# The state output of an SSM and MoE block made token by token, with the gate folded into its weights

## The chip, the cores and the metric
The kernel runs on one core of one Trainium2 chip. Times are microseconds of device time of that core, and lower is better. TensorE (PE in the profile) does the matmuls and transposes, its weight loads are listed as PEld, VectorE is DVE, ScalarE is ACT, GpSimd is POOL, and SyncE (SP) issues most transfers.

## What is computed
Sixteen sequences of 256 tokens, 128 values a token, go through one block of two halves. Each has a scale, a shift and a gate (`ga`, `gb`) for each sequence, made from a small matrix `c`.

```python
mod = (silu(c) @ wmod)                      # per sequence: sa, ca, ga, sb, cb, gb
ga = sign(ga) * max(|ga|, 0.25)             # gb alike
h = layernorm(x) * (1 + ca) + sa
# first half, a state space layer over the tokens of a sequence
B = h @ WB.T + bB;  Delta = softplus(h @ Wd.T + bd);  dA = exp(A * Delta)
Ct = shifted cumprod(dA);  s = cumsum((dA - 1) / (A + EPS) * B / (Ct + EPS))
y = Ct * (Ct * s)                           # tokens x 64
x = x + ga * (y @ Wo.T + bo)                # the output that the change is about
# second half, 64 experts of 64 units, of which each token takes 8, and a shared one
h = layernorm(x) * (1 + cb) + sb
x = x + gb * (shared(h) + routed(h))
```

## The kernel before
The tokens are worked on in G = 8 groups of two sequences (512 tokens, TL = 4 tiles of 128). All weights of the experts stay in SBUF, split into a high and a low part (`up_hi`, `up_lo`, `down_hi`, `down_lo`), so that a float32 product is made of three faster ones. A group's experts are NC = 33 chunks of 128 hidden units: chunk 0 is the shared expert, 1 to 32 are pairs of experts.

Each engine runs its own list of steps, written out by hand. A *turn* of the loop is a group: step j of it issues on TensorE the three `up` matmuls of chunk j + 6 and the three `down` matmuls of chunk j (L1576, L1577, L1580, then L1590, L1591, L1593, 512 columns each). ScalarE applies SiLU to the result in PSUM (L533) and rounds the weighted product to `g_hi` (L545), VectorE weighs it into `g_ring` (L993), and GpSimd makes the remainder `g_lo` (L422), for which the third `down` matmul waits. Turn 0 and the last are written out, the turns between are a hardware loop. Between chunks each engine does pieces of the state half of the next groups, at steps given by the tables `PE_NEXT`, `ACT_NEXT`, `DVE_NEXT` (group g + 1) and `..._AHEAD` (group g + 2).

The pieces that the change touches, in the order of a group: `state_out` on GpSimd makes `y_sb` (states on the partitions: 64 of the first sequence, 64 of the second; tokens along the row). `state_out` on TensorE (step 4, L1499) keeps the transposed weights `Wo_T` stationary and streams 256 tokens of each sequence, once for each half of the partitions, into banks `Q_ps` and `T_ps`: the result has the 128 values on the partitions. `gate1` on ScalarE (step 4, L452) multiplies by the gate and adds `BOGA`, which is gate times `bo`, into `uT`. `residual1` on TensorE (step 5, L1438) transposes the four tiles of `uT` back to tokens on the partitions, into `Q_ps`, and `residual1` on VectorE (step 5, L880) adds them to `x_sb`. Then come the moments of the second layer norm (L887), `normalise2`, `norm2` and the router. `norm1` on TensorE (step 8) transposes the group after next into `T_ps`.

The first group goes through all this alone, ahead of the loop, in a hand-made interleaving in which VectorE computes the decays of groups 0 and 1 (L811, L812, L816 are the decay of group 1, which needs `rates(1)` of ScalarE, L482). Meanwhile the weights arrive: ScalarE rounds each piece (`split` for W_up, L607; `split_down` for W_down, L600, out of four buffers `stage` that must first be free) and GpSimd makes the low parts (L393, L405). TensorE fills idle time with transposes of the identity (L1530), partly tied to marks of VectorE's chain (`pulse`). PSUM has eight banks: four `up_ps`, `V_ps` (VectorE's), `down_ps`, `T_ps`, `Q_ps`.

## Time and profile before
| | |
|---|---|
| median of 3 runs | 459.62 us (459.34 to 459.88) |
| the profiled execution's own time | 458.6 us |
| its span, first to last instruction | 456.8 us |
| mean granted TensorE clock | 0.987 of full speed |
| busy: TensorE, VectorE, ScalarE, GpSimd | 442.0, 378.2, 370.5, 361.6 us |
| busy time of TensorE's weight loads | 355.0 us |

The span is what the profiler saw of the program's instructions; the time of the execution includes a little around it. Busy is the time in which an engine has at least one instruction in flight. A matmul's recorded duration (0.39 us for 512 columns) is longer than the distance to the next one (0.23), since they are pipelined: distances between starts tell what an instruction costs. A granted clock of 1.0 is 2.4 GHz, 0.5 is 1.2 GHz.

### The profile page before, as it was taken

What the parts mean: (1) busy time and instruction counts of PE and PEld (TensorE: products, weight loads), DVE (VectorE), ACT (ScalarE), POOL (GpSimd) and SP (SyncE); (2) the same over time, 40 slices, a digit from 0 to 9 for tenths busy, and PEclk for the clock granted to TensorE, in tenths of its full rate; (3) what the DMA queues carried; (4) which work ended last, traced back from release to release, by engine and by line L of the source; (5) the groups of instructions that cost most, each with busy time, mean ns of one, the idle gap of its engine ahead of it and who ended that gap; (6) DMA issues with size and microseconds to landing.
All of it is one profiled execution on the core that took longest, in us unless ns stands there. A gap on an engine that the chain in (4) does not pass through costs nothing.

```text
span 456.8 us, 9416 instructions
## 1 busy us (share of the span) xinstructions
PE 442.0 (97%) x2141; PEld 355.0 (78%) x2141; DVE 378.2 (83%) x1142; ACT 370.5 (81%) x742; POOL 361.6 (79%) x293
## 2 busy tenths in 40 slices
PE   8958899999999999999999999999999999999996
PEld 7747678877887878877887878877887878878884
DVE  6879878999889997999889988999889976845551
ACT  2735389878998889878988889878988889888884
POOL 2675187888878897888878797988879798879995
PEclk8898999999999999999999999999999999999999
DMA  7890397549753787549662976459662986379840
GB/s 176 189 249 3 79 213 195 149 123 243 186 168 88 206 199 208 142 111 242 190 176 65 235 195 190 138 136 240 164 184 64 246 234 179 98 196 242 222 112 23
DMA packets 45417, 76.50 MB, mean 167 GB/s; under 512 B 14528, under 2 KB 29136, under 8 KB 45392
## 3 DMA queue, kind: packets, MB, share of 16 engines
q1 hardware_dynamic: 42448, 75.42, 64.0%
q10 hardware_dynamic: 2944, 0.80, 0.8%
q8 instruction: 9, 0.15, 0.2%
q14 instruction: 16, 0.13, 0.1%
HBM read 73.05 MB, written 3.15 MB: 167 GB/s over the span
## 4 chain that ended last, share of the span: by engine, by line
PE 89%; DVE 6%; issue 1%; ACT 1%; DMA 1%; POOL 1%; POOLq 0%; DVEq 0%; ACTq 0%; SPq 0%
PE down_ps L1590 13%; PE down_ps L1593 13%; PE down_ps L1591 13%; PE up_ps L1576 12%; PE up_ps L1580 12%; PE up_ps L1577 12%; PE T_ps L1438 2%; PE Q_ps L1516 1%; PE up_ps L1530 1%; PE T_ps L1463 1%; PE Q_ps L1499 1%; PE Q_ps L1438 1%; DMA x_sb<-in_L_attn_x 1%; POOL g_lo L422 1%; PE T_ps L1564 1%
## 5 line engine op out<-in xcount | busy, mean ns | idle before, releaser
L422 POOL TENSOR_TENSOR g_lo<-g_ring,g_hi 128x512 fp32r<-128x512 f32 x256 | 329.2, 1312 | 64.5 <-ACT g_hi L545 62.1
L993 DVE TENSOR_TENSOR g_ring<-up_ps,cw_b 128x512 f32<-128x512 f32 x252 | 166.1, 683 | 45.6 <-ACT up_ps L533 26.5
L545 ACT CAST g_hi<-g_ring 128x512 fp32r<-128x512 f32 x256 | 156.9, 614 | 15.6 <-PE down_ps L1593 11.4
L533 ACT ACTIVATE up_ps<-up_ps 128x512 f32<-128x512 f32 x252 | 147.6, 586 | 2.8 <-PE up_ps L1580 1.3
L1590 PE MATMUL down_ps<-g_hi,down_lo 128*128 128x512 f32 x256 | 106.2, 415 | 0.0
L1593 PE MATMUL down_ps<-g_lo,down_hi 128*128 128x512 f32 x256 | 101.5, 396 | 0.4 <-POOL g_lo L422 0.3
L1591 PE MATMUL down_ps<-g_hi,down_hi 128*128 128x512 f32 x256 | 101.0, 394 | 0.0
L1576 PE MATMUL up_ps<-h_hi,up_lo 128*128 128x512 f32 x249 | 98.4, 395 | 0.8 <-DVE g_ring L989 0.8
L1580 PE MATMUL up_ps<-h_lo,up_hi 128*128 128x512 f32 x249 | 98.2, 395 | 0.0
L1577 PE MATMUL up_ps<-h_hi,up_hi 128*128 128x512 f32 x249 | 98.1, 394 | 0.0
L1593 PEld LDWEIGHTS down_ps<-g_lo,down_hi 128*128 128x128 f32 x256 | 48.1, 188 | 12.6 <-POOL g_lo L422 1.3
L1590 PEld LDWEIGHTS down_ps<-g_hi,down_lo 128*128 128x128 f32 x256 | 48.3, 188 | 11.0 <-issue 2.0
L1576 PEld LDWEIGHTS up_ps<-h_hi,up_lo 128*128 128x128 f32 x249 | 46.9, 188 | 12.4 <-issue 1.6
L1577 PEld LDWEIGHTS up_ps<-h_hi,up_hi 128*128 128x128 f32 x249 | 46.9, 188 | 11.0
L1580 PEld LDWEIGHTS up_ps<-h_lo,up_hi 128*128 128x128 f32 x249 | 46.8, 188 | 10.9
L1591 PEld LDWEIGHTS down_ps<-g_hi,down_hi 128*128 128x128 f32 x256 | 48.4, 189 | 8.7
L1530 PE MATMUL up_ps<-ident 128*128 128x128 f32 x117 | 20.3, 325 | 5.7 <-DVE p_sb L1296 1.6
L1530 PEld LDWEIGHTS up_ps<-ident 128*128 128x128 f32 x117 | 16.3, 168 | 8.4 <-DVE p_sb L1296 1.8
L405 POOL TENSOR_TENSOR down_lo<-stage,down_hi 128x1024 fp32r<-128x1024 f32 x4 | 9.4, 2366 | 8.3 <-ACT down_hi L600 5.3
L531 ACT ACTIVATE T_ps<-T_ps 128x512 f32<-128x512 f32 x8 | 4.7, 583 | 9.6 <-PE T_ps L1571 9.6
L489 ACT ACTIVATE xn<-x_sb,ln 128x128 f32 (+1 forms) x28 | 11.5, 483 | 0.8 <-DVE ln L774 0.5
L393 POOL TENSOR_TENSOR up_lo<-stage,up_hi 128x1024 fp32r<-128x1024 f32 x4 | 9.4, 2367 | 2.9 <-ACT up_hi L607 2.9
(297 smaller groups left out, 514.0 us busy)
## 6 DMA issues: line engine op xcount, KB each, us to landing
cw_b<-cw_d SPq DMA_DIRECT2D x252, 256.0 KB, 4.2
stage<-in_L_ffn_W_down SPq DMA_DIRECT2D x4, 512.0 KB, 7.1
...
```

The lines of the kernel that those rows point to most:

```text
L422: nc.gpsimd.tensor_tensor(g_lo[:, half_slot(ch)], g_ring[:, place_of(ch)], g_hi[:, half_slot(ch)].bitcast(fp32), ALU.subtract).then_inc(lo ...
L533: nc.scalar.activation(up_ps[slot(ch)][:], up_ps[slot(ch)][:], ACT.Silu).then_inc(s_done, 1)
L545: nc.scalar.copy(g_hi[:, half_slot(ch)], g_ring[:, place_of(ch)]).then_inc(hi_done, 1)
L993: nc.vector.tensor_tensor(g_ring[:, place_of(ch)], up_ps[slot(ch)][:], cw_b[:, q % SLOTS, place * GT:(place + 1) * GT], ALU.mult).then_inc ...
L1438: last = nc.tensor.transpose(dst[:, t * P:(t + 1) * P], src(t), ident[:])
L1530: nc.tensor.transpose(bank[:, 0:P], ident[:], ident[:])
L1576: nc.tensor.matmul(u[:], up_lo[:, ch, :], h2_hi[:], start=True, stop=False)
L1577: middle = nc.tensor.matmul(u[:], up_hi[:, ch, :], h2_hi[:], start=False, stop=False)
L1580: nc.tensor.matmul(u[:], up_hi[:, ch, :], h2_lo[:], start=False, stop=True).then_inc(up_done, 1)
L1590: nc.tensor.matmul(down_ps[:], down_lo[:, ch - 1, :], g_hi[:, half_slot(ch)], start=False, stop=False)
L1591: nc.tensor.matmul(down_ps[:], down_hi[:, ch - 1, :], g_hi[:, half_slot(ch)], start=False, stop=False)
L1593: nc.tensor.matmul(down_ps[:], down_hi[:, ch - 1, :], g_lo[:, half_slot(ch)], start=False, stop=ch == NC - 1).then_inc(down_done, 1)
```

## The change
The output is made token by token. `y_sb` is now the stationary operand, 128 tokens of one sequence at a time, and the weights move: eight matmuls of 128 columns, which alternate between the two halves of the partitions, give tokens on the partitions at once. So there is no `uT`, no gate on ScalarE and no transposing back. VectorE adds the result to `x_sb` from both PSUM banks in two instructions.

The gate moves into the weights: at the start GpSimd multiplies `Wo` by the gate of each sequence (`Wo_scaled`, 128 x 1024, in a part of `g_ring` that isn't in use yet), TensorE transposes it for the eight groups (`turn_Wo`) and ScalarE copies it into `Wo_T`, now 128 x 8 x 128. In the hardware loop ScalarE copies the weights of a group to a fixed place, `Wo_now` (`output_weights`). The gated bias is spread over the partitions with matmuls against the identity (`spread_bo`, a bank for four sequences), copied to `bo_rows` by ScalarE, and added to `x_sb` by GpSimd (`add_bias`) after the first layer norm has read it: group 0 and 1 at the start, the others at step 17 of the turn two ahead. At the start `rates(1)` goes ahead of the first `split_down` on ScalarE, and `residual1(0)` on VectorE between two steps of the decay.

```diff
+        Wo_T = sb("Wo_T", [P, G, D])
+        Wo_now = sb("Wo_now", [P, D])
+        bo_rows = sb("bo_rows", [P, BATCH, D])
...
-        uT = sb("uT", [D, GT])
...
+        Wo_scaled = g_ring[:, GRING - 2:GRING].rearrange("p s (g h n) -> p (s g) h n", h=2, n=N)
...
-        PE_NEXT = dict(state_out=4, residual1=5, norm2=13, affinities=14, route=24)
+        PE_NEXT = dict(state_out=4, norm2=13, affinities=14, route=24)
         PE_AHEAD = dict(norm1=8, project_step=10, project_B=16, spread=19)
         PE_FINISH = 33
-        ACT_NEXT = dict(gate1=4, normalise2=11, norm2=12, router=14, hand_over_weights=23)
...
+        ACT_NEXT = dict(normalise2=11, norm2=12, router=14, hand_over_weights=23)
+        ACT_AHEAD = dict(output_weights=13, normalise1=6, norm1=7, step_size=10, rates=18)
...
+        POOL_BIAS = 17
...
+                    pool.wait_ge(Wo_in, 32)
+                    nc.gpsimd.tensor_tensor(
+                        Wo_scaled, Wo_sb[:].unsqueeze(1).broadcast_to([P, G, 2, N]),
+                        mod[:, GA].rearrange("p (g h) -> p g h", h=2).unsqueeze(3).broadcast_to([P, G, 2, N]),
+                        ALU.mult).then_inc(wo_scaled, 1)
+
+            def add_bias(g):
+
+                pool.wait_ge(xn1_done, TL * (g + 1))
+                pool.wait_ge(bo_done, 1 if isinstance(g, int) and g < 2 else 4)
+                if isinstance(g, int) and g < 2:
+                    if g == 0:
+                        pool.wait_ge(xn1_half, 2)
+                nc.gpsimd.tensor_tensor(x_sb[:, g].rearrange("p (h u) d -> p h u d", h=2),
+                                        x_sb[:, g].rearrange("p (h u) d -> p h u d", h=2),
+                                        bo_rows[:, bass.ds(2 * g, 2)].unsqueeze(2).broadcast_to([P, 2, TL // 2, D]),
+                                        ALU.add).then_inc(bias_done, 1)
...
+            add_bias(0)
             for k in range(2):
                 split_down(k)
             pool.wait_ge(xn2_half, 2)
...
+            add_bias(1)
...
+                    if not last and j == POOL_BIAS:
+                        add_bias(g + 2)
...
-            def gate1(g):
-                act.wait_ge(y_ps, g + 1)
-                modulate(uT, (Q_ps, T_ps), GA, BOGA, g, u_done)
+            def output_weights(g):
+
+                act.wait_ge(y_ps, g)
+                nc.scalar.copy(Wo_now[:].rearrange("p (o d) -> p o d", o=1), Wo_T[:, bass.ds(g, 1)]).then_inc(wo_done, 1)
...
             split(2)
             act.wait_ge(wT_ps, 2)
-            nc.scalar.copy(Wo_T[:], up_ps[0][:, N:N + D])
-            nc.scalar.copy(cent_T[:], up_ps[0][:, N + D:N + D + E]).then_inc(wT_done, 1)
+            nc.scalar.copy(Wo_T[:, 0:2].rearrange("p g d -> p (g d)"), up_ps[0][:, N:N + 2 * D])
+            nc.scalar.copy(cent_T[:], up_ps[0][:, N + 2 * D:N + 2 * D + E]).then_inc(wT_done, 1)
+            act.wait_ge(bo_ps, 1)
+            nc.scalar.copy(bo_rows[:, 0:4].rearrange("p b d -> p (b d)"), T_ps[:]).then_inc(bo_done, 1)
             split(3)
+            rates(1, down_ps)
             split_down(0)
-            rates(1, down_ps)
-            act.wait_ge(gates_done, 1)
-            act.wait_ge(y_ps, 1)
-            modulate_first(uT, Q_ps, GA, BOGA, u_done)
             split_down(1)
+            for n, (k, bank) in enumerate(((3, up_ps[3]), (1, Q_ps), (2, T_ps))):
+                act.wait_ge(bo_ps, n + 2)
+                nc.scalar.copy(bo_rows[:, 4 * k:4 * k + 4].rearrange("p b d -> p (b d)"), bank[:]).then_inc(bo_done, 1)
+            act.wait_ge(wT_ps, 4)
+            nc.scalar.copy(Wo_T[:, 2:6].rearrange("p g d -> p (g d)"), up_ps[2][:])
+            nc.scalar.copy(Wo_T[:, 6:8].rearrange("p g d -> p (g d)"), up_ps[0][:, N:N + 2 * D]).then_inc(wT_done, 1)
             split_down(2)
             normalise_first(ln2_done, ln2, xn2, xn2_done)
...
-                    if j == following["gate1"]:
-                        gate1(g + 1)
+                    if not last and j == ahead["output_weights"]:
+                        output_weights(g + 2)
...
             def residual1(g):
-                dve.wait_ge(u_ps, g + 1)
-                mark(nc.vector.tensor_tensor(x_sb[:, g].rearrange("p t d -> p (t d)"),
-                                             x_sb[:, g].rearrange("p t d -> p (t d)"), Q_ps[:], ALU.add))
+                dve.wait_ge(y_ps, g + 1)
+                dve.wait_ge(bias_done, g + 1)
+                for half in (1, 0):
+                    tiles = slice(half * TL // 2, (half + 1) * TL // 2)
+                    nc.vector.tensor_tensor(x_sb[:, g, tiles].rearrange("p t d -> p (t d)"),
+                                            x_sb[:, g, tiles].rearrange("p t d -> p (t d)"),
+                                            (Q_ps, T_ps)[half][:, half * S:(half + 1) * S], ALU.add).then_inc(sum_read, 1)
 
             def moments2_a(g):
+                dve.wait_ge(sum_read, 2 * g + 2)
...
-            dve.wait_ge(gates_done, 1)
-            dve.wait_ge(y_ps, 1)
-            modulate_first(uT, T_ps, GA, BOGA, u_half)
+            dve.wait_ge(y_done, 1)
             decay_a(1, down_ps)
+            residual1(0)
             decay_rest(1)
-            residual1(0)
             moments2_a(0)
...
+                pe.wait_ge(sum_read, 2 * g)
...
-                for half in range(2):
-                    rows = slice(half * N, (half + 1) * N)
-                    last = nc.tensor.matmul((Q_ps, T_ps)[half][:, half * S:(half + 1) * S], Wo_T[rows, :], y_sb[rows, :],
-                                            start=True, stop=True)
+                if not isinstance(g, int):
+                    pe.wait_ge(wo_done, g - 1)
+                for u in range(TL // 2):
+                    for half in range(2):
+                        rows = slice(half * N, (half + 1) * N)
+                        weights = Wo_T[rows, g, :] if isinstance(g, int) else Wo_now[rows, :]
+                        last = nc.tensor.matmul((Q_ps, T_ps)[half][:, (half * TL // 2 + u) * P:(half * TL // 2 + u + 1) * P],
+                                                y_sb[rows, u * P:(u + 1) * P], weights, start=True, stop=True)
                 last.then_inc(y_ps, 1)
-
-            def residual1(g):
-                transpose_tiles(Q_ps, lambda t: uT[:, t * P:(t + 1) * P], u_done, 2, g).then_inc(u_ps, 1)
...
+            def turn_Wo(bank, g0, g1):
+
+                for g in range(g0, g1):
+                    last = nc.tensor.transpose(bank[:, (g - g0) * D:(g - g0 + 1) * D],
+                                               Wo_scaled[:, g].rearrange("d h n -> d (h n)"), ident[:])
+                return last
+
+            def spread_bo(k, bank):
+
+                for b in range(4):
+                    last = nc.tensor.matmul(bank[:, b * D:(b + 1) * D], mod[:, BOGA, 4 * k + b:4 * k + b + 1].broadcast_to([D, P]),
+                                            ident[:], start=True, stop=True)
+                last.then_inc(bo_ps, 1)
...
-            pe.wait_ge(Wo_in, 32)
-            nc.tensor.transpose(up_ps[0][:, N:N + D], Wo_sb[:].rearrange("d h n -> d (h n)"), ident[:])
+            pe.wait_ge(wo_scaled, 1)
+            turn_Wo(up_ps[0][:, N:N + 2 * D], 0, 2)
             pe.wait_ge(cent_in, 16)
-            nc.tensor.transpose(up_ps[0][:, N + D:N + D + E], cent_sb[:], ident[0:E, 0:E]).then_inc(wT_ps, 1)
+            nc.tensor.transpose(up_ps[0][:, N + 2 * D:N + 2 * D + E], cent_sb[:], ident[0:E, 0:E]).then_inc(wT_ps, 1)
+            pe.wait_ge(h1_done, 4)
+            pe.wait_ge(gates_done, 1)
+            spread_bo(0, T_ps)
             for i in range(2, 10):
                 pulse(i, BUSY[6], up_ps[1])
             spread(1, down_ps)
             keep_busy(BUSY[7], up_ps[1])
             pe.wait_ge(wT_done, 2)
+            pe.wait_ge(bo_done, 1)
             state_out(0)
-            keep_busy(BUSY[8], up_ps[1])
-            transpose_first((Q_ps, Q_ps), lambda t: uT[:, t * P:(t + 1) * P], u_done, u_half, 1).then_inc(u_ps, 1)
+            turn_Wo(up_ps[2], 2, 6).then_inc(wT_ps, 1)
+            turn_Wo(up_ps[0][:, N:N + 2 * D], 6, 8).then_inc(wT_ps, 1)
+            spread_bo(3, up_ps[3])
+            pe.wait_ge(sum_read, 2)
+            spread_bo(1, Q_ps)
+            spread_bo(2, T_ps)
             keep_busy(BUSY[9], up_ps[1])
             for i in range(10, 13):
                 pulse(i, BUSY[10], up_ps[1])
+            pe.wait_ge(bo_done, 4)
+            pe.wait_ge(wT_done, 3)
             transpose_first((T_ps, up_ps[0]), lambda t: xn2[:, t], xn2_done, xn2_half, 2).then_inc(xn2_ps, 1)
...
-                    if j == following["residual1"]:
-                        residual1(g + 1)
```

## Rows read from the trace of the kernel before
**Rows 1.** The page, busy time (share of the span) and instructions of each engine

```profile
PE 442.0 (97%) x2141; PEld 355.0 (78%) x2141; DVE 378.2 (83%) x1142; ACT 370.5 (81%) x742; POOL 361.6 (79%) x293
```

**Rows 2.** Stages: length, busy of PE, PEld, DVE, ACT, POOL, granted clock, DMA

```profile
30.00:35.00 5.00, 2.08 (x15) 1.60 (x15) 4.64 (x21) 2.24 (x3) 4.09 (x2) 1.00 0.59 143
35.00:39.00 4.00, 3.87 (x19) 3.42 (x20) 3.40 (x15) 1.64 (x4) 1.87 (x1) 0.57 0.00 0
60.00:412.00 352.00, 352.00 (x1646) 283.61 (x1645) 310.64 (x906) 308.14 (x629) 295.01 (x236) 1.00 0.67 174
```

**Rows 3.** Order in time, a middle turn's state output: start, duration, engine, line

```profile
111.80 0.40 PE L1580 MATMUL up_ps<-h_lo,up_hi 128*128 128x512 f32 x1
...
112.13 0.48 PE L1499 MATMUL Q_ps<-y_sb,Wo_T 64*128 64x256 f32 x1
...
112.24 0.19 PEld L1499 LDWEIGHTS Q_ps<-y_sb,Wo_T 64*128 64x128 f32 x1
...
112.45 0.38 PE L1499 MATMUL Q_ps<-y_sb,Wo_T 64*128 64x256 f32 x1
...
112.76 0.50 PE L1590 MATMUL down_ps<-g_hi,down_lo 128*128 128x512 f32 x1
...
113.10 0.39 PE L1591 MATMUL down_ps<-g_hi,down_hi 128*128 128x512 f32 x1
```

**Rows 4.** Order in time on TensorE, around residual1's four transposes

```profile
114.03 0.39 PE L1580 MATMUL up_ps<-h_lo,up_hi 128*128 128x512 f32 x1
...
114.93 0.39 PE L1591 MATMUL down_ps<-g_hi,down_hi 128*128 128x512 f32 x1
```

**Rows 5.** Order in time on TensorE, first weights spread, column halves in turn

```profile
47.98 1.09 PE L1551 MATMUL Q_ps<-ident,cw 128*64 128x128 f32 x16 [0.40 <-DVE cw L968]
49.00 0.20 PEld L1523 LDWEIGHTS up_ps<-ident,cw 128*128 128x128 f32 x2 [0.17 <-issue]
```

**Rows 6.** Order in time at the start, 27 to 32 us [idle before <- releaser]

```profile
27.05 0.42 DVE L1241 TENSOR_TENSOR y_sb<-V_ps,Ct 128x256 f32<-128x256 f32 x1
27.59 0.18 PEld L1499 LDWEIGHTS Q_ps<-y_sb,Wo_T 64*128 64x128 f32 x1 [0.95 <-issue]
...
28.29 1.05 ACT L600 CAST down_hi<-stage 128x1024 fp32r<-128x1024 f32 x1 [6.04 <-DMA stage<-in_L_ffn_W_down]
28.44 0.54 DVE L735 TENSOR_SCALAR uT<-T_ps,mod 128x256 f32<-128x256 f32 x1 [0.96 <-PE T_ps L1499]
...
29.70 0.56 ACT L583 ACTIVATE uT<-Q_ps,mod 128x256 f32<-128x256 f32 x1
29.88 0.49 DVE L811 TENSOR_SCALAR V_ps<-down_ps,A 128x256 f32<-128x256 f32 x1 [0.90 <-ACT down_ps L482]
...
30.31 0.66 PE L1544 MATMUL Q_ps<-ident,uT 128*128 128x128 f32 x4 [1.40 <-ACT uT L583]
...
31.20 0.68 DVE L880 TENSOR_TENSOR x_sb<-x_sb,Q_ps 128x512 f32<-128x512 f32 x1
...
31.93 0.29 DVE L887 BATCH_NORM_STATS2 stats<-x_sb 128x6 f32<-128x128 f32 x1
```

**Rows 7.** Order in time, a middle turn: the addition, and norm1's four transposes

```profile
168.09 0.68 DVE L880 TENSOR_TENSOR x_sb<-x_sb,Q_ps 128x512 f32 x1
```

```profile
169.86 0.60 PE L1438 MATMUL T_ps<-ident,xn 128*128 128x128 f32 x4
```

**Rows 8.** Order in time: low parts of chunks 20 and 21, chunk 21's third matmul

```profile
186.16 2.56 POOL L422 TENSOR_TENSOR g_lo<-g_ring,g_hi 128x512 fp32r<-128x512 f32 x2
```

```profile
191.57 0.40 PE L1593 MATMUL down_ps<-g_lo,down_hi 128*128 128x512 f32 x1
```

**Rows 9.** ScalarE's groups, 26 to 56 us: count, busy us, mean ns, idle before

```profile
L572 ACT ACTIVATE g_ring<-up_ps 128x512 f32<-128x512 f32 x4 | 2.2, 604 | 2.4 <-PE up_ps L1580 2.4
```

**Rows 10.** Order in time on GpSimd: a split at the start, the first low part

```profile
19.23 2.37 POOL L393 TENSOR_TENSOR up_lo<-stage,up_hi 128x1024 fp32r<-128x1024 f32 x1 [2.85 <-ACT up_hi L607]
...
55.38 1.30 POOL L422 TENSOR_TENSOR g_lo<-g_ring,g_hi 128x512 fp32r<-128x512 f32 x1 [10.14 <-ACT g_hi L545]
```

**Rows 11.** Order in time, ScalarE's half of the second normalisation of group 0

```profile
36.44 0.88 ACT L578 ACTIVATE xn<-x_sb,ln 128x128 f32<-128x128 f32 x2 [3.49 <-DVE ln L909]
```

11 lines of the change are left out of this document (5 added, 6 removed).

## Prediction
> **What bounds the kernel now.** I read the page first, then the busy time by stage, then the chain that ended last, and where the change touches the kernel each engine's order in time. On the page TensorE has an instruction in flight for 97% of the span [rows 1]. The stage table splits this. From 60 to 412 us TensorE is busy for all 352 us at a granted clock of 1.00, while VectorE, ScalarE and GpSimd have 41, 44 and 57 us to spare [rows 2]. So in the turns of the loop only TensorE's own stream counts, unless something makes it wait. The start is different: from 30 to 35 us TensorE is busy for 2.08 us of 5, and from 35 to 39 us it does small work at a mean clock of 0.57 [rows 2]. The chain there goes through VectorE, with short visits to the others: each link counts, and TensorE's own time mostly does not. The change touches both: seven turns, and the start once.
>
> **The turns: TensorE.** Plain matmuls start 0.2325 us apart (113.10 to 114.03 is four steps) [rows 3, 4]. From the last "up" matmul to the second "down" matmul are two steps, 0.465. With the old state output between them it is 113.10 - 111.80 = 1.30, so the output costs 0.835 us; with the four transposes of residual1 it is 114.93 - 114.03 = 0.90, so they cost 0.435, 0.109 each. The output is replaced and the transposes go: 1.27 us a turn.
>
> The new output has 8 matmuls of two passes (fp32 leaves two records), so 16 records in 8 pairs, one of each half of the rows, with 128 stationary and 128 moving columns each. To price them I take the old output apart [rows 3]. It starts at 112.13, 0.10 later than a plain step. Its second load comes 0.107 after the first and its second pass 0.32 after the first pass: one load of 0.107 in the open, then 0.213 of streaming for 256 columns. The second pass streams to 112.66; the next load stands at 112.76, 0.10 later, and its own 0.107 shows in the 0.34 us to L1591. That both halves fit between 112.13 and 112.76 says that they run side by side. So 0.10 + 0.107 + 0.10 + 0.107 = 0.41 us are fixed and 2 x 0.213 are streaming. The fixed part stays. The streaming becomes 8 pairs of half the columns, 0.107 us each, with a load of 0.107 to hide under each. Nearest row: L1551, 16 records of 128 moving columns that alternate between two halves of the array, takes 49.00 - 47.98 = 1.02 us; less a load of 64 columns (0.05) and the 0.10 at the end that is 0.109 a pair [rows 5]. Its halves are halves of the columns, mine of the rows, and its loads are half as wide. Bounds for a pair: 0.107 if all overlaps (no row shows 128 fp32 columns in less), 0.214 if a load never lies under its own half's streaming. I take 0.11, because the second load at 112.24 lies under the first pass, and L1551 alternates as the new loop does. The new output is 0.41 + 8 x 0.11 = 1.29 us against 1.27 removed. The turns gain nothing: +0.02 each, with 0.12 a pair +0.10; over seven **+0.2 us**, between -0.1 and +0.7.
>
> The Trainium skill, "TensorE: Matmul & The Clock Gate", section "Packing small matmuls", says that a weight load overlaps matmuls in flight only where the row group differs. By that the pair would cost 0.214 and the sum would be that of rival A. Rows 3 speak against it: the second load of a half starts while that half streams.
>
> **The turns: the others.** ScalarE loses two gates (0.56 each at the start [rows 6]) and gets a copy: less work, and it has room either way. VectorE's addition of 0.68 us becomes two of about 0.42 (256 elements, as for y_sb [rows 6]), the second started 0.33 later: it ends 0.1 later, 0.4 with register addresses. What is late next is norm1 on TensorE, which now waits for both additions, since they read T_ps. In a middle turn the addition ends at 168.77 and norm1 starts at 169.86 [rows 7], 1.1 us of cover; without it TensorE would stall for what is missing. GpSimd gets an addition of 128x512 in six turns, 1.28 us as for g_lo [rows 8], with register addresses perhaps 1.5. Behind it stand the g_lo parts of chunk 21 and on, and the third "down" matmul of each waits for them. Chunk 21's part ends at 186.16 + 2.56 = 188.72 and its matmul starts at 191.57 [rows 8]: 2.85 us of cover. Cost zero, also at twice the price; from 2.9 us on it would stall TensorE.
>
> **The start.** y_sb is ready at 27.47. VectorE waits for the output until 28.44 and gates its half. ScalarE waits for a transfer until 28.29, splits it, and only then does rates(1), so VectorE's decay starts at 29.88. ScalarE gates the other half at 29.70, TensorE transposes at 30.31, VectorE adds at 31.20 and starts the moments at 31.93 [rows 6].
>
> In the new order rates(1) stands ahead of that split. TensorE is done with what it needs by 26.64, as it idles 0.95 before 27.59, and ScalarE idles for 6.04 before 28.29, from 22.25 [rows 6]. The wider Wo_T (some 0.15) and the first copy of bo_rows (0.60 [rows 9]) come before, so it is free at about 23. With some 0.55 of length rates(1) is done by 27.3, and the decay runs at 27.53 to 28.02 and 28.05 to 28.48. The old output let VectorE start 28.44 - 27.59 = 0.85 after its first load, of which 0.107 + 0.427 were load and streaming and 0.32 the rest; the new one needs 0.107 + 0.88 + 0.32 = 1.31: 28.90. Additions at 28.90 and 29.23, the rest of the decay at 29.56 to 29.99, moments at 30.04: **1.89 us earlier**.
>
> Does what is added get in the way? GpSimd: Wo_scaled, 128x1024, 2.37 us as its neighbour, fits into the 2.85 us in which GpSimd idles before 19.23 [rows 10]; three splits follow, to 26.3, then add_bias(0) to 27.6, 1.3 us before it is wanted; add_bias(1) comes after the last split, in the 10.14 us before 55.38 [rows 10]. TensorE: each bank of bo_rows is 8 records, 0.9 us, in its idle time. ScalarE: its splits end at 29.34 and 31.2. Of the other copies of bo_rows (three of 0.60), the last two wait for TensorE, which can write those banks only after the addition, at 31.1 and 32.2 at most. Then Wo_T (0.5 + 0.4) to about 33.6 and the third split (1.05) to 34.7. The normalisation, now at 36.44 [rows 11], would be wanted at 34.55: it is 0.15 to 0.4 late. Against that, the transposes behind it fall into the stretch with the mean clock of 0.57, most of it at 1.2 GHz; more work on TensorE between 29 and 33 may keep 2.4, which is 0.107 a transpose, at most 0.4 us. Everything up to 54 us hangs on these transposes. Gain of the start 1.5 to 2.1, taken as **1.8**.
>
> **Sum.** The profiled execution took 458.6 us, 456.8 of it span. 458.6 - 1.8 + 0.2 = 457.0. It lay 1.0 below the median of the runs, 459.62; on that, 459.62 - 1.6 = **458.0 us**. About 0.2%, 0.9 us, is what a measurement of this kernel can tell from nothing.
>
> **Rivals.**
> A. A load doesn't hide under its own half's streaming: 0.214 a pair, 8 x 0.104 = 0.83 more a turn, 5.8 in seven: 458.0 + 5.8 = 463.8, slower. It decides from 0.14 a pair on: 56 pairs by 0.03 eat the 1.8. For it: no row shows eight pairs of row halves. Against: rows 3 and 5. Chance 0.14.
> B. GpSimd is late at the start. If operands with broadcasts cost double, Wo_scaled runs to 21.1, the splits to 28.2, add_bias(0) to 30.8; the addition waits 1.9 us and the gain is gone: 459.8, no change. It bites once the bias is done after 28.90. For it: the trace has no such operand on GpSimd. Chance 0.12.
> C. ScalarE's copies wait for TensorE: at the half clock from 29 us its 30 records there take 0.21 each, the last bank is full at 35.3, and copies and split end at 37.9, 1.4 after the old 36.44: 461.2. For it: the clock does fall at 35. Against: it is 1.00 from 30 to 35 with less work [rows 2]. Chance 0.06.
> D. The forecast, 457.3 to 458.8. Chance 0.68.
>
> **How the numbers follow.** D's own range is start 1.5 to 2.1 with turns -0.1 to +0.7. A and C, 0.20, may be left out above; B is inside, and 0.3 at either end for the timing itself: 457.0 to 460.2. Faster by over 0.2%, below 458.7: D without its edge, 0.66. Same: B and D's edge, 0.15. Slower: A, C, and of B nothing: 0.19.
>
> **What would show it.** In a middle turn 16 records of the output, and 1.76 us from L1580 to L1591 around them (A: 2.6); TensorE busy throughout, turns as long as before. At the start: rates(1) done by 27.3; the addition at 28.9, moments near 30.05, h2T and the first turn 1.8 earlier. B shows as VectorE waiting for GpSimd at the first addition, C as ScalarE waiting for TensorE before its copies. A stall of TensorE at the third "down" of chunks 21 to 24, or at norm1, would prove my covers wrong.

## The result, and the profile after

The changed kernel takes 455.28 us (median of 4 runs, 455.07 to 455.73) against 459.61 us before: a ratio of 0.9912, with an interval of 0.9899 to 0.9925. I had forecast 458.0 us with a range down to 457.0, so it came out 2.7 us faster than forecast and 1.7 us below the range. The profiled execution took 455.07 us, 453.3 of it span, against 458.6 and 456.8.

The page of the changed kernel, its first part (to be read against [rows 1]: busy us, share of the span, instructions):

```profile
PE 442.2 (98%) x2176; PEld 356.3 (79%) x2176; DVE 378.2 (83%) x1149; ACT 368.2 (81%) x739; POOL 372.9 (82%) x302
```

The same three stages as in [rows 2], of the changed kernel (length, busy of PE, PEld, DVE, ACT, POOL, granted clock, DMA share, GB/s):

```profile
30.00:35.00 5.00, 4.51 (x41) 4.28 (x41) 4.47 (x26) 4.65 (x9) 4.36 (x2) 1.00 0.63 154
35.00:39.00 4.00, 2.86 (x18) 2.07 (x19) 3.82 (x14) 2.15 (x6) 3.60 (x2) 1.00 0.04 8
60.00:412.00 352.00, 351.46 (x1648) 282.94 (x1647) 312.89 (x915) 304.81 (x624) 303.45 (x243) 1.00 0.67 175
```

Three things are new. From 35 to 39 us the granted clock is 1.00, where it was 0.57 after a stretch in which TensorE had been busy for 2.08 us of 5; now it has been busy for 4.51 (that the two belong together is not shown: number 5 below stays at 1.00 after 2.07 us of 5). ScalarE is busy for 4.65 us of the 5 before it: it has become tight there. And from 60 to 412 us TensorE is idle for 0.54 us, where it never was.

**Where the time went.** The start of each turn is the first `down` matmul of chunk 0 (L1586 before, L1637 after). From the profile's records of it:

| | turn 0 starts | length of turns 0 to 6, us |
|---|---|---|
| before | 55.75 | 50.86, 50.98, 50.97, 50.95, 50.96, 50.94, 49.18 |
| after | 53.47 | 51.45, 50.96, 50.78, 50.54, 50.50, 50.50, 48.80 |

The start gains 2.28 us. A turn in the middle gains 0.45 us, which would be 3.1 over seven. But turns 0, 1 and 2 do not have it: 1.8 us are given back, nearly all of it there. What is left is 2.28 + 1.30 = 3.6 us, against 3.5 of span.

**The output in a turn.** Order in time on TensorE in the changed kernel, the first state output in the loop (against [rows 3]); each line is one record with its start and duration:

```profile
110.34 0.40 PE L1631 MATMUL up_ps<-h_lo,up_hi 128*128 128x512 f32 x1
110.67 0.37 PE L1539 MATMUL Q_ps<-Wo_now,y_sb 64*128 64x128 f32 x1
110.67 0.37 PE L1539 MATMUL T_ps<-Wo_now,y_sb 64*128 64x128 f32 x1
110.88 0.27 PE L1539 MATMUL Q_ps<-Wo_now,y_sb 64*128 64x128 f32 x1
110.89 0.27 PE L1539 MATMUL T_ps<-Wo_now,y_sb 64*128 64x128 f32 x1
110.99 0.27 PE L1539 MATMUL Q_ps<-Wo_now,y_sb 64*128 64x128 f32 x1
111.00 0.27 PE L1539 MATMUL T_ps<-Wo_now,y_sb 64*128 64x128 f32 x1
111.10 0.27 PE L1539 MATMUL Q_ps<-Wo_now,y_sb 64*128 64x128 f32 x1
111.11 0.27 PE L1539 MATMUL T_ps<-Wo_now,y_sb 64*128 64x128 f32 x1
...
111.65 0.39 PE L1642 MATMUL down_ps<-g_hi,down_hi 128*128 128x512 f32 x1
```

There are eight records, four pairs, and not the 16 records that I had costed. The loop runs over `TL // 2` = 2 tiles and two halves: four matmuls of two passes. "Eight matmuls" in the description of the change above is my miscount, and the prediction rests on it. The price of a pair was right: the starts 110.88, 110.99, 111.10 are 0.107 to 0.11 apart. From L1631 to L1642 it is 111.65 - 110.34 = 1.31 us, 1.30 for the old output [rows 3]. So the new output costs 0.84 us, what the old one did, and the four transposes are saved whole. From the second pair on the loads do not show: each pair starts 0.11 behind the last.

**The start.** Order in time in the changed kernel (against [rows 6] and [rows 11]):

```profile
26.56 1.28 POOL L418 TENSOR_TENSOR x_sb<-x_sb,bo_rows 128x512 f32<-128x512 f32 x1
26.93 0.54 ACT L508 ACTIVATE down_ps<-down_ps,bBr,rA 128x256 f32<-128x256 f32 x1 [3.70 <-PE down_ps L1525]
27.45 0.42 DVE L1278 TENSOR_TENSOR y_sb<-V_ps,Ct 128x256 f32<-128x256 f32 x1
28.54 1.05 ACT L627 CAST down_hi<-stage 128x1024 fp32r<-128x1024 f32 x1 [1.07 <-DMA stage<-in_L_ffn_W_down]
28.77 0.42 DVE L915 TENSOR_TENSOR x_sb<-x_sb,T_ps 128x256 f32<-128x256 f32 x1
29.11 0.42 DVE L915 TENSOR_TENSOR x_sb<-x_sb,Q_ps 128x256 f32<-128x256 f32 x1
30.00 0.87 DVE L924 BATCH_NORM_STATS2 stats<-x_sb 128x6 f32<-128x128 f32 x4
33.48 1.08 ACT L627 CAST down_hi<-stage 128x1024 fp32r<-128x1024 f32 x1
34.52 0.88 ACT L605 ACTIVATE xn<-x_sb,ln 128x128 f32<-128x128 f32 x2
34.52 0.60 DVE L762 TENSOR_SCALAR xn<-x_sb,ln 128x128 f32<-128x128 f32 x2
35.83 0.54 DVE L767 TENSOR_SCALAR h2T<-up_ps,mod 128x256 f32<-128x256 f32 x1
```

From `y_sb` to the moments it is 2.55 us, where it was 4.88; from there to `h2T` it is 5.83, where it was 6.16, since the transposes between them now run at a clock of 1.00. That is not shown to come from the change: the old form has the same 5.83 at 1.00 in numbers 5 and 10 below, and changed kernels fall to the half clock too, only later (from 41.2, 37.5 and 38.7 us in numbers 1, 6 and 7). From `y_sb` to `h2T` it is 8.38 now against 11.04 (38.09 - 27.05). This profile lost 0.40 of the 2.66 before `y_sb`, which came at 27.45. Note the two lines at 34.52: ScalarE ends its third split just when VectorE has the rates of the norm. Two chains end together there.

**The wait in turn 0.** The weighings of chunks 9 and 10 on VectorE and TensorE's only wait for VectorE from 60 to 412 us that the profile lists, of the changed kernel; then the weighing of chunk 9 in the kernel before:

```profile
60.25 0.69 DVE L1030 TENSOR_TENSOR g_ring<-up_ps,cw_b 128x512 f32<-128x512 f32 x1 [1.62 <-DMA cw_b<-cw_d]
...
64.48 0.69 DVE L1030 TENSOR_TENSOR g_ring<-up_ps,cw_b 128x512 f32<-128x512 f32 x1
...
65.23 0.50 PE L1627 MATMUL up_ps<-h_hi,up_lo 128*128 128x512 f32 x1 [0.54 <-DVE g_ring L1030]
```

```profile
62.06 0.69 DVE L993 TENSOR_TENSOR g_ring<-up_ps,cw_b 128x512 f32<-128x512 f32 x1 [0.95 <-DMA cw_b<-cw_d]
```

At the start of the loop twelve transfers of 256 KB bring the expert weights, about 1.1 us each, back to back. The weighing of chunk 9 waits for one of them, behind it VectorE has 3.5 us of the first norm, and only then it weighs chunk 10, for which TensorE waits. Before, that weighing stood 6.31 us behind the first `down` matmul; now it stands 6.78 behind it, although TensorE needs it 0.44 earlier. `down` of chunk 8 comes 0.81 us later, relative to the gain until then. Since that matmul stands 6.15 us behind the weighing of chunk 9 (the table at numbers 9 and 10), the 0.47 by which the weighing is later is the larger part by my estimate, and the earlier need the rest.

**The ends of turns 0 and 1.** VectorE's scan for `Ct` and GpSimd's operation beside it, in the changed kernel at the end of turns 0, 1 and 2:

```profile
99.27 2.93 POOL L446 TENSOR_TENSOR g_lo<-g_ring,g_hi 128x512 fp32r<-128x512 f32 x2 [0.58 <-ACT g_hi L572]
99.43 1.68 DVE L876 TENSOR_TENSOR_SCAN Ct<-dA,zeros 128x255 f32<-128x255 f32 x1
...
150.31 1.76 DVE L876 TENSOR_TENSOR_SCAN Ct<-dA,zeros 128x255 f32<-128x255 f32 x1
...
201.13 0.68 DVE L876 TENSOR_TENSOR_SCAN Ct<-dA,zeros 128x255 f32<-128x255 f32 x1
201.16 3.00 POOL L446 TENSOR_TENSOR g_lo<-g_ring,g_hi 128x512 fp32r<-128x512 f32 x2 [0.75 <-ACT g_hi L572]
```

and in the kernel before, end of turn 0:

```profile
101.06 0.68 DVE L844 TENSOR_TENSOR_SCAN Ct<-dA,zeros 128x255 f32<-128x255 f32 x1
101.12 4.33 POOL L422 TENSOR_TENSOR g_lo<-g_ring,g_hi 128x512 fp32r<-128x512 f32 x3 [0.80 <-ACT g_hi L545]
```

Where the scan starts first, by 0.03 to 0.06 us, it takes 0.68 us. Where GpSimd is 0.16 ahead it takes 1.68. The weighings behind the scan are then late, and TensorE's steps at the turn's end show it: 105.23, 105.59, 105.93 where plain steps are 0.23:

```profile
105.23 0.40 PE L1638 MATMUL down_ps<-gsh_hi,dsh_hi 128*128 128x512 f32 x1
105.59 0.50 PE L1627 MATMUL up_ps<-h_hi,up_lo 128*128 128x512 f32 x1
105.93 0.39 PE L1628 MATMUL up_ps<-h_hi,up_hi 128*128 128x512 f32 x1
```

Against the kernel before, the two turn ends lose 0.36 and 0.40 us. These and the 0.81 of turn 0 are 1.6 of the 1.8 us given back.

### The profile page after: what moved, and what is told of

The parts are those of the page before. It is cut to its first block, busy times and chain, and to the rows that moved or that the text cites. A ratio compares the mean times of both kernels' runs of the same rounds, so it can differ in the third digit from the quotient of the medians.

```text
span 453.3 us, 9534 instructions
## 1 busy us (share of the span) xinstructions
PE 442.2 (98%) x2176; PEld 356.3 (79%) x2176; DVE 378.2 (83%) x1149; ACT 368.2 (81%) x739; POOL 372.9 (82%) x302
## 4 chain that ended last, share of the span: by engine, by line
PE 86%; DVE 7%; DMA 3%; issue 1%; ACT 1%; SPq 1%; POOL 1%; POOLq 0%; DVEq 0%; ACTq 0%
PE down_ps L1641 13%; PE down_ps L1644 13%; PE down_ps L1642 12%; PE up_ps L1627 12%; PE up_ps L1631 12%; PE up_ps L1628 12%; PE T_ps L1473 2%; DMA cw_b<-cw_d 1%; PE Q_ps L1553 1%; PE T_ps L1499 1%; PE Q_ps L1539 1%; SPq L331 1%; DMA x_sb<-in_L_attn_x 1%; POOL g_lo L446 1%; PE T_ps L1615 1%
## 5 line engine op out<-in xcount | busy, mean ns | idle before, releaser
L572 ACT CAST g_hi<-g_ring 128x512 fp32r<-128x512 f32 x256 | 157.0, 614 | 20.2 <-PE down_ps L1644 13.4
L1642 PE MATMUL down_ps<-g_hi,down_hi 128*128 128x512 f32 x256 | 101.0, 395 | 0.0
L1631 PE MATMUL up_ps<-h_lo,up_hi 128*128 128x512 f32 x249 | 98.3, 395 | 0.0
L1642 PEld LDWEIGHTS down_ps<-g_hi,down_hi 128*128 128x128 f32 x256 | 48.4, 189 | 9.0
L1631 PEld LDWEIGHTS up_ps<-h_lo,up_hi 128*128 128x128 f32 x249 | 46.8, 188 | 10.8
L1581 PE MATMUL up_ps<-ident 128*128 128x128 f32 x113 | 18.6, 321 | 2.2 <-POOL minus_one L364 1.5
L1581 PEld LDWEIGHTS up_ps<-ident 128*128 128x128 f32 x113 | 15.9, 168 | 3.7 <-POOL minus_one L364 1.5
L515 ACT ACTIVATE xn<-x_sb,ln 128x128 f32 (+1 forms) x28 | 11.6, 484 | 2.8 <-DVE ln L806 2.3
L521 ACT ACTIVATE xn<-x_sb,ln 128x128 f32 (+1 forms) x28 | 11.5, 489 | 0.0
```

Of the source, the lines that this page charges most:

```text
L515: nc.scalar.activation(xn1[:, t], x_sb[:, g, t], ACT.Identity, scale=ln1[:, 0, t:t + 1], bias=ln1[:, 1, t:t + 1]).then_inc(xn1_done, 1)
L572: nc.scalar.copy(g_hi[:, half_slot(ch)], g_ring[:, place_of(ch)]).then_inc(hi_done, 1)
L1581: nc.tensor.transpose(bank[:, 0:P], ident[:], ident[:])
L1631: nc.tensor.matmul(u[:], up_hi[:, ch, :], h2_lo[:], start=False, stop=True).then_inc(up_done, 1)
L1642: nc.tensor.matmul(down_ps[:], down_hi[:, ch - 1, :], g_hi[:, half_slot(ch)], start=False, stop=False)
```

## The experiments

All are edits of the changed kernel, except the fifth and the tenth. They ran on other chips than the first runs. The kernel before had a median of 459.06 to 459.59 us there, but its single runs spread from 458.1 to 460.9, so a median of a few runs is uncertain by some 0.5 us, and I read mainly the profiles. Their starts differ by when `y_sb` comes (25.96 to 28.85 us without the padding of numbers 9 and 10), so distances from `y_sb` and lengths of turns are compared. In every unpadded profile, of both forms, that time goes with the clock: `y_sb` comes at 25.96 and 26.02 where TensorE's granted clock rises to 1.00 at 13.4 and 13.6 us, at 27.02 to 27.06 where that is at 14.8 to 14.9, at 27.18 to 27.54 for 15.4 to 16.4, and at 28.70 to 28.85 for 17.3 to 17.5. What sets the clock there was not tested.

**1. The output doubled.** Each matmul of the new output is issued twice.

```diff
+                        for _ in range(2):
                             last = nc.tensor.matmul(...)
```

> The changed kernel with every matmul of the new output issued twice (eight pairs where it has four), at the start and in each turn, with the same result. If the pairs that I costed (0.107 us each, so 0.43 us for four more) are what the output costs, then the first turn begins 0.4 us later, each of the seven turns is 0.43 us longer, and the time is 455.3 + 0.4 + 7 x 0.43 = 458.7 us, 0.7 us above what I had predicted for this very number of pairs. Rival: the pairs did not matter, the loads of row halves hide behind the matmuls: at most 0.2 us a turn, 456.5 us.

459.38 us, ratio 1.0001 (0.9986 to 1.0016). Its turns are 51.1 us long in the middle of the loop, 0.57 more than 50.5. From `y_sb` to `h2T` it is 8.91, 0.53 more. The order in time on TensorE (first and last lines of the output):

```profile
113.25 0.40 PE L1632 MATMUL up_ps<-h_lo,up_hi 128*128 128x512 f32 x1
...
114.13 0.27 PE L1540 MATMUL Q_ps<-Wo_now,y_sb 64*128 64x128 f32 x1
114.15 0.37 PE L1540 MATMUL T_ps<-Wo_now,y_sb 64*128 64x128 f32 x1
114.25 0.27 PE L1540 MATMUL Q_ps<-Wo_now,y_sb 64*128 64x128 f32 x1
114.35 0.27 PE L1540 MATMUL T_ps<-Wo_now,y_sb 64*128 64x128 f32 x1
...
115.12 0.39 PE L1643 MATMUL down_ps<-g_hi,down_hi 128*128 128x512 f32 x1
```

From L1632 to L1643 it is 1.87 us, against 1.31. The pairs count, and the rival of hidden pairs falls. Four more pairs are 0.43; the other 0.13 is mostly the 0.1 by which the two halves fall out of step once, at 114.15 to 114.35. So with the number of pairs that I had costed, a middle turn is 0.12 longer than before, where I had priced 0.02, and the kernel is level with the one before. The 458.0 of the forecast would have been too low for it as well: its turn 0 is 52.26 us, where it was 50.86 before, a loss that no term of mine has.

**2. The second group's rates behind the first split again.**

```diff
-            rates(1, down_ps)
             split_down(0)
+            rates(1, down_ps)
             split_down(1)
```

> The changed kernel with ScalarE's first half of the down-weight split (1.05 us) put back ahead of the second group's rates. Theory: the move brought the start forward, since VectorE's decay and with it the addition and the moments wait for the rates: the moments start 0.6 to 1.0 us later, and the time is 455.9 to 456.3 us. Rival: the start is set by y and the output alone, whichever way ScalarE is ordered: 455.3 us.

457.90 us, ratio 0.9979 (0.9966 to 0.9991). The loss is larger than either expectation. ScalarE and VectorE in order of time:

```profile
25.96 0.42 DVE L1278 TENSOR_TENSOR y_sb<-V_ps,Ct 128x256 f32<-128x256 f32 x1
28.53 1.04 ACT L627 CAST down_hi<-stage 128x1024 fp32r<-128x1024 f32 x1 [5.96 <-DMA stage<-in_L_ffn_W_down]
29.48 0.53 ACT L508 ACTIVATE down_ps<-down_ps,bBr,rA 128x256 f32<-128x256 f32 x1
30.14 0.49 DVE L843 TENSOR_SCALAR V_ps<-down_ps,A 128x256 f32<-128x256 f32 x1 [3.76 <-ACT down_ps L508]
```

It is not the split's 1.05 us that counts but the DMA in front of it. `y_sb` is ready earlier than in any other profile, and it makes no difference: the transfer lands at 28.5, and the moments start at 32.23, as late as before (31.93). In this order the token-by-token output brings nothing at the start. Number 6 below is the fair match, the same kernel up to there but for this order, with `y_sb` at 26.02: its moments start at 28.57 and its `h2T` comes at 36.57, 1.5 us earlier than the 38.07 here. I had named the order of the two; I had not seen that it decides whether the start gains.

**3. The scan reads PSUM.** In the loop the decay's factors are written a second time, into PSUM, and the scan takes them from there.

```diff
-                mark(nc.vector.scalar_tensor_tensor(dA[:], p_sb[:], 1.0, V2, ALU.add, ALU.mult))
+                nc.vector.scalar_tensor_tensor(dA[:], p_sb[:], 1.0, V2, ALU.add, ALU.mult)
+                mark(nc.vector.scalar_tensor_tensor(V2, p_sb[:], 1.0, V2, ALU.add, ALU.mult))
...
-                mark(nc.vector.tensor_tensor_scan(Ct[:, 1:S], dA[:, 0:S - 1], zeros[:, 0:S - 1], 1.0,
+                mark(nc.vector.tensor_tensor_scan(Ct[:, 1:S], V2[:, 0:S - 1], zeros[:, 0:S - 1], 1.0,
```

> The changed kernel with the decay's factors written to PSUM as well in each turn (one more VectorE operation of 0.42 us), and the scan for Ct reading them from there, so that it has one input in SBUF in place of two. Theory of the port: a scan with both inputs in SBUF that starts behind a running operation of GpSimd is held until that one ends (1.68 and 1.76 us for 0.68 at the end of turns 0 and 1). Then all scans take 0.69 us, the waits of TensorE at those two turn ends (0.36 and 0.40 us) go, and the time is 454.5 us, at most 0.3 us more if the added operation does not hide. Rival: the scans are slow for another reason and stay at 1.7 us in the first two turns: 455.3 us or more.

455.12 us, ratio 0.9908 (0.9890 to 0.9926). GpSimd is 0.49 us ahead of the scan at the end of turn 0, and the scan takes 0.68 all the same:

```profile
100.47 2.59 POOL L446 TENSOR_TENSOR g_lo<-g_ring,g_hi 128x512 fp32r<-128x512 f32 x2 [0.59 <-ACT g_hi L572]
```

```profile
100.96 0.68 DVE L881 TENSOR_TENSOR_SCAN Ct<-V_ps,zeros 128x255 f32<-128x255 f32 x1
```

All scans for `Ct` in the loop are 0.68, with GpSimd 0.29 to 0.49 ahead of each, and the two turn ends are 0.39 and 0.41 us shorter. So it is the second operand in SBUF that makes the scan wait.

**4. and 6. The first norm one step later, or earlier, in turn 0.**

```diff
-            turn(0)
+            turn(0, ahead=dict(DVE_AHEAD, moments1_a=5, moments1_b=5, deviations1_a=5, deviations1_b=5))
```

> The changed kernel with VectorE's moments and rates of the first norm (3.4 us in a row) issued one step later in turn 0 alone. Theory: in turn 0 the weighing of chunk 9 waits for its expert weights by DMA (1.62 us), and the norm's chain behind it then holds the weighing of chunk 10 to 64.48, although its weights had landed at 60.77; one step later the chain stands behind that. TensorE's wait of 0.54 us at 65.2 and the rest of the 0.8 us given back in turn 0 goes: 454.6 us. Rival: turn 0 is bound by the DMA of the expert weights (1.12 us for each), whatever the order: 455.3 us, and the wait only moves to a later chunk.

457.20 us, ratio 0.9968 (0.9951 to 0.9986): worse. Chunk 8 is another 1.4 us later, because now ScalarE has the rates late and TensorE's transposes of that norm wait:

```profile
66.63 1.39 PE L1473 MATMUL T_ps<-ident,xn 128*128 128x128 f32 x4 [1.25 <-ACT xn L515]
```

With 3 for 5 in the same line the chain stands a step earlier.

> The changed kernel with the moments and rates of the first norm one step EARLIER in turn 0 alone (one step later they had delayed the transposes of the norm by 1.25 us). Theory: VectorE stands idle for 0.94 and 1.62 us before the weighings of chunks 7 and 9, for expert weights that the DMAs bring 1.1 us apart; the chain of 3.4 us then runs inside the second of those waits, the weighing of chunk 10 ends near 63.3 in place of 65.1, and TensorE's wait at 65.23 and the other losses of turn 0 (0.8 us) go: 454.5 us. Rival: the rate of the DMAs binds turn 0 itself: 455.3 us, the wait only moves.

455.95 us, ratio 0.9919 (0.9895 to 0.9944). Chunk 7 is 0.95 us later and chunk 8 makes up 0.58 of it: turn 0 is 0.4 us longer than in the first profile. The theory of both runs fell; of the rival in number 6 it holds that the wait only moved, from chunk 8 to chunk 7. Of the three steps tried, the one that the changed kernel has costs least.

**5. The kernel before, with rates and gate ahead of the split.**

```diff
-            split_down(0)
             rates(1, down_ps)
             act.wait_ge(gates_done, 1)
             act.wait_ge(y_ps, 1)
             modulate_first(uT, Q_ps, GA, BOGA, u_done)
+            split_down(0)
```

> The kernel before, with one edit on ScalarE at the start: the second group's rates and its half of the gate stand ahead of the first down-weight split, which waits for its weights by DMA until 28.3 us. Theory: what held the addition at 31.20 us in the kernel before was that wait, not the form of the output; then its moments start 0.9 to 1.2 us earlier after y than the 4.88 us of before, and the time is 458.4 to 458.8 us where before has 459.6. Rival: the gate, the transposes and the addition after them set the start, and the order changes nothing: 459.6 us.

458.56 us, ratio 0.9984 (0.9968 to 0.9999). From `y_sb` to the moments it is 3.89 us, where it was 4.88, and to `h2T` 9.71, where it was 11.04, as expected. But this profile does not show that the order did it. Its `y_sb` came at 28.73, behind the landing of the split's weights (28.36 in this trace), where in the first profile of the kernel before it came at 27.05, ahead of it. With a late `y_sb` the kernel before has the same distances in its old order, as number 10 shows, where nothing but the padding is new (3.88 to the moments, 9.71 to `h2T` at 44.48):

```profile
34.77 0.42 DVE L1241 TENSOR_TENSOR y_sb<-V_ps,Ct 128x256 f32<-128x256 f32 x1
...
38.65 0.29 DVE L887 BATCH_NORM_STATS2 stats<-x_sb 128x6 f32<-128x128 f32 x1
```

So 9.71 is what the old form takes when the split does not hold it, and 8.38 what the new one takes: 1.33 us belong to the form. The other 1.33 of the 2.66 that the change gains between these two are what the wait for the split's weights and the half clock had cost in the profile before. Whether the order alone saves them in the old form is left to the median, 0.6 us below the kernel before, with an interval of the ratio that ends just under 1. Number 2 shows that without the order the new form saves nothing.

**7. The scan one step earlier.**

```diff
-... decay_d1=26, decay_d2=27, state_a=27 ...
+... decay_d1=26, decay_d2=26, state_a=27 ...
```

> The changed kernel with the scan for Ct issued one step earlier in each turn, ahead of a weighing in place of behind it, and nothing added. Theory of the port: it then starts while GpSimd is idle or ahead of its operation, takes 0.68 us in every turn, and the waits of TensorE at the ends of turns 0 and 1 go: 454.5 us. Rival: the scan there pushes the weighing behind it by 0.68 us and meets GpSimd's operation in other turns: 455.3 us or more.

454.80 us, ratio 0.9902 (0.9886 to 0.9919). The scan is ahead of GpSimd by 0.34 us or more in each turn and takes 0.68 or 0.69 everywhere:

```profile
100.03 0.68 DVE L876 TENSOR_TENSOR_SCAN Ct<-dA,zeros 128x255 f32<-128x255 f32 x1
```

TensorE's steps at the end of turn 0 are plain again (0.23 each, from 106.18), and the two turn ends are 0.38 and 0.41 us shorter. This undoes that loss and costs nothing.

**8. Four transposes put back in each turn.**

```diff
+                if not (isinstance(g, int) and g == 0):
+                    for t in range(TL):
+                        nc.tensor.transpose((Q_ps, T_ps)[t // 2][:, t * P:(t + 1) * P], ident[:], ident[:])
                 for u in range(TL // 2):
```

> The changed kernel with four transposes of 128x128 put back on TensorE in each turn, ahead of the output (of the identity, into places that the output then overwrites), none at the start. Theory: what TensorE sheds is what the turns gain, 0.435 us each: the time is 455.3 + 7 x 0.435 = 458.3 us. Rival: TensorE has slack there and the gain of the turns came from VectorE and ScalarE, which lose the gate and the wait for it: 455.5 us.

458.47 us, ratio 0.9981 (0.9968 to 0.9993). Its middle turns are 50.95 to 50.98 us, the length that they had before the change. What TensorE sheds is what a middle turn gains; VectorE and ScalarE have no part in it. Turn 0 is 51.91 us all the same, where it was 50.86. TensorE's chunks come there as late as in the kernel before, up to chunk 7 (10.81 us behind the first `down`, 10.79 before), and chunk 8 is still 0.87 late; and the scan at the end of turn 0 takes 1.67. So the shorter stream is not what costs most in turn 0.

**9. and 10. 110 more instructions at the start of TensorE's program.** The landings of the weights in turn 0 (above) are even in the kernel before and uneven after: counted from the first `down` matmul the sixth, eighth and tenth load land at 6.28, 8.53 and 10.77 us before, and at 6.75, 8.93 and 11.11 after, 0.3 to 0.5 late. In the same stretch there is a transfer of another queue. The queues in the 13 us of these loads, kernel before (52.7 to 66) and changed kernel (50.4 to 63.5): packets, MB, share of 16 engines.

```profile
q1 hardware_dynamic: 862, 2.86, 93.6%
```

```profile
q1 hardware_dynamic: 864, 2.88, 91.0%
q8 instruction: 1, 0.02, 0.6%
```

It falls 2.15 us behind the first `down` matmul; in the kernel before such a packet comes 12.0 us behind it. To move it, waits that are met at once are added:

```diff
             pe.wait_ge(ident_done, 1)
+            for _ in range(110):
+                pe.wait_ge(ident_done, 1)
```

> The changed kernel with 110 instructions more in TensorE's program at its very start, which do nothing but wait for a semaphore that is already there. Theory: in every run of the changed kernel so far one transfer of 16 KB of queue 8 (instruction fetch) falls 1.6 to 2.9 us behind the first down matmul, in the middle of the back-to-back loads of the expert weights, and takes 0.9 to 1.25 us of one DMA engine; the second half of each pair of loads then lands some 0.5 us late, and turn 0 loses 0.4 to 0.8 us. In the kernel before it falls 12 us behind. If these fetches follow the place in TensorE's program, 110 instructions more move it ahead of the loads, turn 0 is 48.4 us long as in the kernel before (48.9 to 49.3 now), and the time is 454.8 us, if the padding itself costs nothing. Rival: the fetch has no part in it, or is another engine's and stays; turn 0 stays at 48.9 to 49.3 us: 455.3 us.

> The same 110 waits of no effect at the start of TensorE's program in the kernel BEFORE. Theory of the fetch: its transfer moves from 12.0 us behind the first down matmul to about 2 us behind it, into the loads of the expert weights, and turn 0 grows from 48.39 to 48.8 to 49.3 us: 460.2 us where before has 459.6. Rival: no effect, turn 0 stays at 48.39 us and the time at 459.6.

The padding is not free: TensorE's first instruction starts 5.95 us later in both, 0.054 us for each wait, `y_sb` comes 7.0 us later in the changed kernel and 7.7 in the kernel before, and the times are 462.67 us (ratio 1.0079, 1.0060 to 1.0098) and 465.45 us (1.0139, 1.0120 to 1.0158). The fetch did move, to 4.9 us ahead of the first `down` matmul in the changed kernel and to 5.4 behind it in the kernel before, and with it the landings: even, 1.1 us apart, in the padded changed kernel; uneven from the eighth on in the padded kernel before. So the fetch follows the place in TensorE's program, and where it falls among the loads, those behind it land unevenly.

What it costs, these two runs do not settle. Turn 0 is 48.75 us to its last chunk in the padded changed kernel (48.85 unpadded, 48.4 expected) and 48.43 in the padded kernel before (48.39 unpadded, 48.8 to 49.3 expected). But in the padded changed kernel the fetch falls beside the store that the loads wait for. That store lands 2.56 us ahead of the first `down` instead of 3.13, the loads are issued 0.6 us later, and the sixth lands at 6.68, evenly but late. In the padded kernel before the sixth has landed, at 5.89, when the unevenness begins. The other runs say more. In all twelve unpadded changed kernels the fetch falls 1.55 to 2.94 us behind the first `down`, and the sixth load lands at 6.75 to 7.56. In the old form, with the fetch at 12.0 or 5.4, it lands at 5.89 to 6.28. This points to the fetch as the cause of the late weights. A run that moves the fetch and nothing else is missing.

What decides the length of turn 0 is when the weighing of chunk 9 gets its weights. In all the changed kernels that keep the order of turn 0, `down` of chunk 8 stands 6.14 or 6.15 us behind it (numbers 2, 7, 11 and 14, not in the table, too):

| us behind the first `down` | before | after | 1 | 3 | 8 | 9 | 12 | 13 |
|---|---|---|---|---|---|---|---|---|
| weighing of chunk 9 | 6.31 | 6.78 | 7.58 | 7.30 | 7.26 | 6.70 | 6.96 | 7.05 |
| `down` of chunk 8 | 12.54 | 12.92 | 13.73 | 13.45 | 13.41 | 12.84 | 13.10 | 13.19 |

**11. The third down-weight split later.**

```diff
-            split_down(2)
             normalise_first(ln2_done, ln2, xn2, xn2_done)
...
             hand_over_tokens(0)
+            split_down(2)
```

On GpSimd its half goes behind `h2_lo` likewise.

> The changed kernel with ScalarE's third down-weight split (1.08 us) and GpSimd's half of it put behind the hand-over of the first group's tokens. Theory: in all the changed kernels but those with a late y, the start is set by ScalarE and not by the output: the first tokens of the second norm (h2T) stand 7.17 to 7.29 us behind the first split, whose weights land by DMA between 28.5 and 29.7 us, through two splits, five copies of 2.3 us that the change added, and the third split. With the third split out of this chain the distance falls to 6.2 us or to where y sets the end; the start comes forward by 0 us (profile of the changed kernel) to 1.0 us, the median is 454.8 us. Rival: y sets the start, nothing moves: 455.3 us.

456.31 us, ratio 0.9942 (0.9925 to 0.9960): in time no better than the unedited kernel (number 12). The profile shows the mechanism. ScalarE now waits 0.91 us for VectorE's rates, and `h2T` (35.57) stands 8.38 us behind `y_sb` (27.19):

```profile
34.26 0.88 ACT L603 ACTIVATE xn<-x_sb,ln 128x128 f32<-128x128 f32 x2 [0.91 <-DVE ln L944]
```

In the changed kernels with a `y_sb` up to 27.6 that keep both splits in place, `h2T` is 7.2 to 7.3 us behind the first split instead, whenever that transfer lands (28.5 to 29.7 us). The one exception is number 14, whose transfer landed first of all (28.42) and whose `h2T` stands 8.39 behind `y_sb`. In number 6 `y_sb` came at 26.02 and `h2T` at 36.57, 10.5 us later: 2.2 us of its early `y_sb` went into ScalarE's chain.

**12. The changed kernel again**, unedited.

> The changed kernel once more, unedited, on the same chip as the two beside it. Theory: its single runs differ by where y comes at the start (25.96 to 28.85 us in the profiles so far), and on this chip the median is 455.3 to 456.3 us. The sixth load of expert weights and the down matmul of chunk 8 stand 6.17 us apart, as in all profiles so far. Rival: 455.3 us, as in the first runs, so that the kernels beside it are to be set against that.

456.22 us (455.59 to 458.04), ratio 0.9935 (0.9914 to 0.9956). The first runs had 0.9912; between chips and starts the gain of the change is 0.65 to 0.9%. Its turns are those of the first profile to 0.2 us, with the slow scans at the same two ends. Its ScalarE is 0.3 us late for the norm.

**13. Scan earlier and split later together.**

> The changed kernel with the scan for Ct one step earlier and the third down-weight split behind the hand-over of the tokens. Theory: the two gains add: 0.8 us from the two turn ends, where the scan no longer stands behind GpSimd, and 0 to 1 us at the start, where ScalarE no longer holds the second norm: 0.8 to 1.2 us below the unedited changed kernel beside it. Rival: the weights of turn 0 come by DMA at their own time, so that an earlier start is lost there again: 0.8 us below, from the scan alone.

455.69 us, ratio 0.9909 (0.9888 to 0.9930). Turns 0 to 2 are 0.81 us shorter together than in number 12 (152.57 us from the first `down` of turn 0 to that of turn 3, against 153.38), and `h2T` is 8.38 us behind `y_sb`, not 8.70. Both mechanisms add in the profile. In time the two kernels differ by 0.5 us with intervals that overlap. The two profiled executions took 455.73 and 455.70 us, since this one's `y_sb` came at 28.70, 1.2 us later. Number 7 had the lowest median of all, 454.80, and the lowest ratio with it.

**14. No bias additions in the turns.**

```diff
+                if not (isinstance(g, int) and g < 2):
+                    pool.sem_inc(bias_done, 1)
+                    return
```

> The changed kernel without GpSimd's additions of the bias to groups 2 to 7 (that part of the result is left out; the additions for the first two groups stay). Theory: these additions (1.28 us each) lie in GpSimd's slack and cost nothing in the turns, so that turns 3 to 6 stay at 50.5 us and the time is that of the unedited changed kernel. Rival: GpSimd's later g_lo hold TensorE or share VectorE's port: without them each turn is 0.1 us or more shorter, 0.5 us in all.

The kernel leaves out the bias of groups 2 to 7. 455.70 us, ratio 0.9924 (0.9901 to 0.9948). GpSimd has 7.3 us less to do from 60 to 412 us, and the middle turns are as long as with it, 50.5; the slow scans at the ends of turns 0 and 1 stay too.

## Why the prediction was wrong

**The step that failed** is the first term of the output: "The new output has 8 matmuls of two passes, so 16 records in 8 pairs". It has four and eight. `range(TL // 2)` is two tiles, I read four. The price of 0.11 a pair, the fixed 0.41 and the transposes' 0.435 were right: 0.41 + 4 x 0.107 = 0.84 is what the trace shows. My own sign for a middle turn was 16 records and 1.76 us around them; there are 8 and 1.31. With the right count my own terms give -0.42 a turn where I wrote +0.02, 2.9 us over seven, and 0.44 more at the start.

**The start.** Forecast -1.8 with eight pairs, so -2.24 with four; it came to -2.28 in the profile. The parts: moments 2.33 us nearer to `y_sb` (forecast 1.89 + 0.44), and 0.33 from the clock in the transposes of the norm, within the 0.4 that I had given as its most. That this sum fits so well is in part luck. I had tied the clock to more work on TensorE, and numbers 5 and 10 keep it at 1.00 without that work. And the 4.88 us that I started from held a wait for the split's weights, whose size hangs on when `y_sb` comes. Against it, `y_sb` itself came 0.40 later, which is scatter of the start: its clock rose at 15.9 us, that of the kernel before at 14.9. ScalarE's normalisation, forecast "0.15 to 0.4 late", was on time in this profile and 0.3 late in number 12. Rival C named the right engine with the wrong cause: ScalarE's chain does bind some runs, because its first split waits for a DMA, not because TensorE's clock falls.

**What was given back**, 1.8 us, was in no term. "In the turns of the loop only TensorE's own stream counts, unless something makes it wait" was the right sentence, but I looked for such waits only at what the change adds (the third `down` of chunks 21 on, `norm1`): these covers held. `norm1` kept 0.2 us of cover in turns 0 and 1 and 0.4 to 0.8 in the middle turns, of the 1.0 that I had left to it. I did not ask what stood just short of a wait already and would be reached earlier: the weights in turn 0 (VectorE's wait for them was in the trace of before), and a scan that was ahead of GpSimd by 0.06 us. Nor did I ask what else moves when a program changes its length: in number 8, where the stream is as long as before, chunk 8 is late all the same. With the right count, my terms would have given 458.6 - 2.24 - 2.94 = 453.4 for the profiled execution, 1.6 below the 455.07 measured. Two misses of opposite sign would then have become one.

**The other rivals.** A: no load of a half shows under alternation, 0.107 a pair throughout; it is refuted by the changed kernel's rows and by number 1. The sentence of the Trainium skill, "TensorE: Matmul & The Clock Gate", section "Packing small matmuls", on which A leaned, that a weight load overlaps matmuls in flight only where the row group differs, does not fit these fp32 pairs: by it they would take 0.214, and the trace has 0.107. B: GpSimd's gated weights took 1.90 us, not 2.37 or twice that, and the bias of group 0 was done at 27.84, 0.9 us before it was wanted.
